# Four cross-attention layers: side work of the small layers moved by a step, masks loaded earlier, and an explicit request for ScalarE's logarithm-and-exponential tables

**Trace summary.** How to read it: one execution, slowest core, us unless ns; L and a number is a source line. 1 busy time by engine, 2 the same in 40 slices (tenths; PEclk the granted TensorE clock), 3 DMA queues, 4 the chain that set the end, 5 groups by cost and what they waited for, 6 DMA issues and landing times.

```text
span 2495.4 us, 47090 instructions
## 1 busy us (share of the span) xinstructions
PE 2280.1 (91%) x16926; PEld 1428.1 (57%) x16926; DVE 1818.0 (73%) x4358; ACT 1195.9 (48%) x2562; POOL 788.7 (32%) x796
## 2 busy tenths in 40 slices
PE   4899999999999999999999898888888999999997
PEld 2456665666655555555555454555555666666666
DVE  2676776777677777777777667888888887777774
ACT  3575665554333333333333335566666655555452
POOL 5211111103457566565756563111111111111000
PEclk6797998999999999999999999999999999999997
DMA  2452221220011010110100123232223322222210
GB/s 82 132 151 59 68 66 47 68 54 35 1 38 56 22 47 28 42 43 26 68 34 34 52 58 122 67 107 75 67 69 85 78 77 79 78 78 78 66 29 3
DMA packets 55475, 154.07 MB, mean 62 GB/s; under 512 B 12700, under 2 KB 17764, under 8 KB 52684
## 3 DMA queue, kind: packets, MB, share of 16 engines
q1 hardware_dynamic: 55244, 151.06, 21.4%
HBM read 123.76 MB, written 27.06 MB: 60 GB/s over the span
## 4 chain that ended last, share of the span: by engine, by line
PE 69%; DVE 16%; issue 6%; ACT 4%; DMA 2%; POOL 2%; SPq 1%; DVEq 0%; ACTq 0%; POOLq 0%
PE bank L972 9%; PE bank L1021 9%; PE bank L924 7%; PE bank L1000 7%; DVE mxp L1703 6%; PE bank L979 5%; PE bank L794 4%; PE bank L852 4%; PE bank L922 3%; PE bank L818 2%; PE bank L693 2%; PE bank L666 2%; DVE early L1699 2%; PE bank L977 1%; PE bank L1009 1%
## 5 line engine op out<-in xcount | busy, mean ns | idle before, releaser
L1256 ACT ACTIVATE P<-bank 128x400 f32<-128x400 f32 x1304 | 642.7, 504 | 827.1 <-PE bank L979 598.1
L1703 DVE TENSOR_REDUCE mxp<-bank 100x1 f32<-100x482 f32 x1152 | 748.1, 655 | 321.2 <-PE bank L924 172.9
L924 PE MATMUL bank<-KS,qreg 97*128 97x482 bf16 x1152 | 440.9, 383 | 78.1 <-DVE mxp L1703 53.3
L633 POOL TENSOR_TENSOR accP<-accP,P 128x400 f32<-128x400 f32 x352 | 366.4, 1041 | 333.0 <-ACT P L1244 202.7
L979 PE MATMUL bank<-qreg,KS 128*128 128x200 bf16 x2304 | 398.0, 254 | 8.4 <-ACT P L1256 6.6
L979 PEld LDWEIGHTS bank<-qreg,KS 128*128 128x128 bf16 x2304 | 219.9, 101 | 173.0 <-issue 48.9
L1699 DVE CUSTOM_DVE_ANT_0 early<-bank,early 100x482 f32<-100x482 f32 x384 | 247.0, 656 | 92.3 <-PE bank L924 85.5
L1021 PE MATMUL bank<-P,vreg 128*128 128x400 f32 x768 | 313.3, 503 | 0.8 <-ACT P L1244 0.8
L1244 ACT ACTIVATE P<-P 128x400 f32<-128x400 f32 x232 | 124.4, 536 | 383.3 <-DVE P L1728 369.5
L1000 PE MATMUL bank<-P,vreg 128*32 128x300 f32 (+1 forms) x4608 | 278.4, 350 | 3.7 <-ACT P L1256 0.6
L535 POOL TENSOR_TENSOR rstd_S<-rstd_S,half_power 100x1 f32<-100x1 f32 x32 | 17.5, 548 | 660.9 <-DVE rstd_S L1333 660.8
(11 more groups left out here) (237 smaller groups left out, 3491.5 us busy)
## 6 DMA issues: line engine op xcount, KB each, us to landing
KS<-scratch_k SPq DMA_DIRECT2D x288, 90.4 KB
KS<-scratch_odd SPq DMA_DIRECT2D x288, 90.4 KB
ctxT<-in_ctxT SPq DMA_DIRECT2D x31, 768.0 KB, 5.0
scratch_k<-kpreg SPq DMA_DIRECT2D x12, 1084.5 KB, 5.0
scratch_odd<-kpreg SPq DMA_DIRECT2D x12, 1084.5 KB, 5.2
switch_w<-in_swq SPq DMA_DIRECT2D x8, 1280.0 KB, 6.2
switch_w<-in_swv SPq DMA_DIRECT2D x8, 1280.0 KB, 5.5
vreg<-in_ctxN SPq DMA_DIRECT2D x8, 768.0 KB, 4.2
```

Source lines behind the costliest of these rows:

```text
L633: pool.tensor_tensor(dst, dst, src, ALU.add).then_inc(*did("p_added", s, g, c))
L924: mm = pe.matmul(dst, qreg[0:BIAS_ROW + 1, t % 2, own], KS[0:BIAS_ROW + 1, h // 2, cols], start=True, stop=True)
L1256: act.activation(P[0:CW, n, :], bank[c % 2][0:CW, 0:GW], ACT.Exp).then_inc(*did("exp", s, g, c))
L1703: V_.reduce_max(mxp[:, GH * g + i, ch:ch + 1], src, AX).then_inc(*did("max_chunk", t, n))
```

**Timings so far.**

| | before |
|---|---|
| time, median of 3 | 2498.11 us (2496.98 to 2498.12) |
| time of the profiled execution | 2497.6 us |
| its span | 2495.4 us |
| PE busy | 2280.1 us (91%) |
| DVE busy | 1818.0 us (73%) |
| ACT busy | 1195.9 us (48%) |
| POOL busy | 788.7 us (32%) |
| chain that ended last, by engine | PE 69%; DVE 16%; issue 6%; ACT 4%; DMA 2%; POOL 2% |

**Computes.**

```python
# layer 0
def rms_norm(x, gamma):
    rms = jax.lax.rsqrt(jnp.mean(xf * xf, axis=-1, keepdims=True) + EPS)
    return (xf * rms * gamma[None, :, None, :]).astype(x.dtype)
q = rms_norm(q, gq)
k = rms_norm(k, gk)
scores = jnp.einsum('bhnd,bhmd->bhnm', q, k) * scale
attn = jax.nn.softmax(scores + bias, axis=-1)
out = jnp.einsum('bhnm,bhmd->bhnd', attn, v)
...
# feed-forward of layers 0, 2 and 3: a router, then gated experts
act = jax.nn.silu(g) * u
...
# layer 3
scores = jnp.where(mask[:, None, :, :] == 0, -1000000000.0, scores)
...
x = x + _L0_xattn_ref(_layernorm(x, axis=-1), ...)
x = x + _L0_ffn_ref(_layernorm(x, axis=-1), ...)
```

**Patch.** In layer 0 the normalisation and the splitting of keys move one step later in program order, as do the first unit of values in all small layers but two sequences and the store of layer 0's keys. In all small layers the output projection, its sum and the norm behind it move one step earlier. One group of layer 2's down projections moves two steps earlier. The mask of a layer 3 sequence is loaded 36 steps earlier (the first one 12). ScalarE gets an explicit load request for the tables that hold both logarithm and exponential at the start and, for keys of sequence 2 on, at step 9, two steps ahead of the logarithm.

```diff
 def norm_steps(t):
-    return (14, 14, 16) if t < 2 else (15, 17, 19)
+    return (14, 14, 16) if t < 2 else (16, 18, 20)
 def value_steps(t):
-    return (24, 25, 26, 27) if t in (2 * B, 2 * B + 1) else (12, 16, 18, 20)
+    return (24, 25, 26, 27) if t in (2 * B, 2 * B + 1) else (13, 16, 18, 20)
-DOWNS = {0: ((39, 6), (50, 7)), 2: ((36, 6), (39, 7), (43, 6), (44, 7)), 3: ((43, 6), (43, 7), (46, 6), (46, 7))}
+DOWNS = {0: ((39, 6), (50, 7)), 2: ((36, 6), (39, 7), (41, 6), (44, 7)), 3: ((43, 6), (43, 7), (46, 6), (46, 7))}
 def out_at(t):
-                return key_lane(t) + (39 if layer(t) == 0 else 21)
+                return key_lane(t) + (40 if layer(t) == 0 else 21)
 def masks():
                 for t in range(3 * B, SLOTS):
-                    yield STEPS * (t - 1)
+                    yield STEPS * (t - 2) + 12 if t > 3 * B else STEPS * (t - 1) - 12
 # gpsimd, keys
-                    yield (23 if l == 0 else 6) + 2 * ch
+                    yield (24 if l == 0 else 6) + 2 * ch
-                    yield (30 if l == 0 else 14) + 2 * ch
+                    yield (31 if l == 0 else 14) + 2 * ch
 # gpsimd, ffn
-                yield 17 if l != 1 else 11
+                yield 16 if l != 1 else 11
 # tensor, ffn: output projection
-                yield 14
+                yield 13
                 ps = unit(7, "y", p)
 # scalar
         def _(act):
+            act.preload_act_table_set("natural_log_exp_and_others")
             act.wait_ge(*seen("setup"))
...
                 if l == 0:
+                    yield 9
+                    if t > 1:
+
+                        act.preload_act_table_set("natural_log_exp_and_others")
                     yield 11
                     act.wait_ge(*full("k_ss", t))
                     act.activation(ktmp[0:96, 0:CH], unit_ps("k_ss", t)[0:96, 0:CH], ACT.Ln, ...)
                     act.activation(ktmp[0:96, 0:CH], ktmp[0:96, 0:CH], ACT.Exp, scale=-0.5)
-                        yield 22 + 2 * ch
+                        yield 23 + 2 * ch
...
-                    yield (29 if l == 0 else 13) + 2 * ch
+                    yield (30 if l == 0 else 13) + 2 * ch
 # vector, ffn
-                yield 15
+                yield 14
                 dve.wait_ge(*full("y", p))
-                yield 15.5
+                yield 14.5
-                yield 16
+                yield 15
-                yield from norm("F", p, X, F, 16, 22)
+                yield from norm("F", p, X, F, 15, 22)
```

**Effect.** The edit saved 1.2% of the run time.

The kernel with the change takes 2463.85 us (median of four, 2462.45 to 2465.58) against 2497.55 us before (median of four, 2489.4 to 2498.12): ratio 0.9881, 95% interval 0.9848 to 0.9915. The profiled execution took 2464.05 us, its span is 2462.2 us.

The account below looks back on a forecast made before the run. TensorE, busy for 91% of the span, was taken to bound the kernel. Gains of 9 us in layer 0, 3.5 us at the start and 6 us from masks sum to 18.5 us, giving 2480 us, range 2468 to 2491 us.

Parts of the forecast that it names:

- the term for layer 0: Layer 0, six slots: 14 us of TensorE waits won, less 5 us for exponentials delayed by remaining loads, 9 us net.
- The moved steps: The other pieces moved in program order, beyond those counted for layer 0 and the masks: counted as zero.
- the strongest way to be slower: Output projection at step 13, behind ScalarE's copy: half a microsecond lost in each of 24 small slots, 2510 us; slower 0.04.
- The masks: Layer 3: earlier transfers end VectorE's 13.8 us of mask waits; other work hides some, so 6 us won.
- The start: Before overlap begins: first load ahead of `expand` and second load of the first two norms, 1.28 us each; 3.5 us won.
- The count of loads: ScalarE's table loads: 17 become about 12, one at the start, six requested at step 9, about five for Tanh.

**Why the prediction was wrong.**

The direction was right, and so were the places: TensorE stood still behind ScalarE's table loads in layer 0 and behind VectorE's waits for masks in layer 3, and the change ends or shortens both. But in layer 0 the time came another way than was counted. The kernel took 2463.85 us, below the whole range of 2468 to 2491 us; 18.5 us were counted and 33.7 us came.

**The main cause of the measured outcome is TensorE's clock in layer 0.** In the kernel before, the block of two table loads, logarithm and exponential left TensorE standing for 2.0 us, and again for 0.9 us, near step 12 of six slots (a slot is one layer of one sequence). In the profiled execution three of these pauses were followed by 13.7, 27.3 and 27.3 us at half clock. Filling the first pause with useless multiplications, with all loads in place, kept the full clock, took layer 0 from 508.1 to 476.3 us and the kernel to 2466.77 us. So the half clock cost 31.8 us there. With the table requests alone, which leave 1.28 us of load ahead of the block and none inside it, layer 0 took 472.8 us and the kernel 2457.69 us.

**The step that failed** is the term for layer 0: 14 us of waits won over the six slots, less 5 us because the loads that remain delay exponentials, 9 us net. It priced the standstill at its own length and put the clock behind it at nothing. The waits themselves came out much as counted: with the request alone, TensorE's waits for the logarithm in these slots fell from 12.0 to 3.7 us and those for exponentials from 5.7 to 1.9 us, and 5.7 us came behind the requested load. At full clock that shortened a slot by 0.7 us (62.8 to 62.1), about 4 us in six slots (an estimate), and the whole change made it 2.2 us longer (62.8 to 65.0). What the standstill really cost came after it, in multiplications at half speed: 11.4 us for one stretch of 27.3 us (74.2 against 62.8 us, same code). The page of the kernel before shows it in its clock row, with digits of 7 and 8 in the slices of layer 0; the forecast made no use of that row. With the whole change layer 0 got 20.9 us shorter (508.1 to 487.2 us): 31.8 us of clock less 10.9 us that the rest of the change took back.

**The moved steps, counted as zero**, cost time. With the output projection, its sum and norm put back, the kernel took 2455.68 us, and layer 3 422.1 instead of 428.5 us. In layer 0 that same step was worth 1.1 us per slot at full clock. Another 1.8 us per slot fall in steps 32 to 37, where two comparisons of VectorE took 0.83 and 1.06 us instead of 0.16 and 0.22 us, each ending just behind the GpSimd subtraction of the keys' splitting, which the change had moved beside them; this is read from the traces, and no run put the splitting back alone. With the 0.7 us that the request gives, the sum is the 2.2 us by which a full-clock slot got longer. The forecast had named the projection as the strongest way to be slower, because it comes right behind the copy that waits for logarithm and exponential. That wait is there (1.3 us at most), but the gains outweighed it.

**The masks**, counted as 6 us, gave 16.7 us in layer 3 when moved alone (439.4 to 422.7 us); 10.9 us of it were left in the whole change. The term was too small twice. It took TensorE to lose less than half of VectorE's 13.8 us of waits, but with the masks alone TensorE's time without work in layer 3 fell by 11.3 us. And three short stretches at half clock (3.4, 3.4 and 6.8 us), each of which began within 2.5 us of the end of such a wait, went too: TensorE's busy time fell by 5.4 us with the same work.

**The start**, counted as 3.5 us, gave 0.4 us (first exponential of slot 0 at 79.3 instead of 79.7 us). The load ahead of the first copy was saved and the wait for it fell from 1.8 to 0.5 us, but the first logarithm began at 28.18 instead of 28.15 us: TensorE, then at half clock, was the one that ScalarE waited for, 8.0 us with the change against 5.9 us before.

**The count of loads** was right, 17 to 12. Their number was not what mattered: with the pause filled all 17 stayed, and the kernel came within 3 us of the changed one.

Open: the end of the kernel got 3.7 us shorter, as the clock rose again inside it (half for 13.7 us instead of for all of the last 30.1 us). The kernels with the pause filled, with the masks alone and with the projection put back did not gain this, and no run says what decides it. Layer 2 got 4.5 us longer in the profiled execution, with its half-clock stretches in other places than before; it was not followed up.

**What to carry to other kernels.**

A pause of the engine that sets the pace can cost far more than its length, where its clock falls after it: read the clock row of the page first, and compare stretches that run the same code at either level, as the two slots of layer 0 that took 62.8 and 74.2 us here. Where two functions that alternate share a set of tables, ask for that set ahead of the place where others wait. A piece moved by one step in program order is not free. If its input is not ready yet, the engine stands there with all that comes behind in its order, as TensorE did at the projection for up to 3.8 us without the request; and it may come to run beside an instruction of another engine that then takes longer. The rest of the change took back about a third of what the clock gave in layer 0 (10.9 of 31.8 us).

**What the runs showed of the hardware that was not expected.**

After a pause in which TensorE was busy for 1.37 of 3.6 us, its clock stayed at the 1.2 GHz level for 27.3 us, though it was busy for 26.11 us of them. The same pause in other slots of the same execution was followed by 3.4 us at half clock or by none, and in the execution with the masks alone moved, whose layer 0 is the same, by long stretches in other slots. The pauses of up to 3.8 us behind the earlier projection, without the request, were followed only by stretches of 3.4 and 6.8 us; what sets the length stays open. The Trainium skill, "TensorE: Matmul & The Clock Gate", Part 1, says that the gate follows how busy TensorE has recently been and that where it switches varies from run to run. The run with the filled pause and the wandering stretches agree. That the clock stayed low through 27.3 us of nearly unbroken work does not follow from it, and here the measurement decides.

One load of tables took 1.28 us, and the function behind it began 0.02 us later (load from 415.57 us, exponential at 416.87 us). The Trainium skill, "ScalarE: Activation LUTs", section "What ACT_TABLE_LOAD costs", gives 1283 ns, which the traces repeat, and about 1380 ns more for a drain, which they do not show here.

A comparison on VectorE of 100x64 elements took 0.22 us with the request alone and 1.06 us with the whole change, in each of five slots; there it began while a GpSimd subtraction of 1.04 us ran and ended 0.08 us after it. VectorE's maxima, where they run beside such a subtraction, kept their 0.66 us (VectorE from 368.17 us, GpSimd from 368.19 us with the whole change).
